# Distance products of relative attention on four row tiles of 32 rows instead of two of 64

## The chip, the cores and the metric

The kernel runs on one core of a Trainium2 chip. The metric is the device time of one execution in microseconds (us), given as the median of several runs. All arithmetic is f32. TensorE is PE below (its weight loads PEld), VectorE DVE, ScalarE ACT, GpSimd POOL, and SyncE, which issues most transfers, SP.

## What is computed

A small vision transformer: 32 images of 37 tokens (36 patches and a class token), width 256, 16 heads of 16, two layers, each an attention block, a second attention block and a mixture of eight experts. The change lies in the first attention block of the first layer, whose scores have two relative terms:

```
q, k, v = heads(x @ Wq + bq), heads(x @ Wk + bk), heads(x @ Wv + bv)
scores  = einsum('bhqd,bhkd->bhqk', q, k)
dist_idx = arange(S)[:, None] - arange(S)[None, :] + M - 1
pos_emb  = dist_emb[dist_idx]                       # [l, r, d]
rel_q   = einsum('bhld,lrd->bhlr', q, pos_emb)
rel_k   = einsum('bhrd,lrd->bhlr', k, pos_emb)
probs   = softmax((scores + rel_q + rel_k) / sqrt(16))
```

With 37 tokens there are 73 distances. So each query and each key, in each head, is multiplied with 73 vectors of 16 numbers (the distance products), and the terms are then picked along diagonals.

## The kernel before

The images go through in 11 groups of three (111 tokens, `TOK`). The first layer's two attention blocks, `rel` (`a1`) and `causal` (`a2`), are written as a software pipeline: turn `n` of `first_layer` does block `rel` of group `n`, the end of `rel` of group `n-1`, block `causal` of group `n-3` and its end for `n-4`. Each engine has its own `first_layer`, in a fixed order written out by hand, with semaphores between engines. Turns 0 to 3 and the last ones are written out, turns 4 to 10 are a loop. `after(...)` is a wait that the first turns leave out. The distance products are in turns 0 to 10.

On PE a turn's middle reads: `project` (L565, queries and keys of `rel`), `output` of `causal` (L629), `distances` (L662), `contexts` of `rel` (L609), `rows_T0` (L672), `project_values` (L576), and so on. On ACT it reads: `queries_keys` (L1068 and L1072 write `kT` and `qT` with the bias), `distances(n, (0, 1, 2))` (L1124), `exps` of `causal` (L1089), `spread_queries` (L1084), `copy_three` (L1039, writes `x3`, three copies of the input that `project_values` needs; it waits for the contexts, whose probabilities lie in the same buffer), `distances(n, (3,))`, `ctx_out` (L1104).

The distance products multiply `kT` and `qT` (128 rows of head and dimension, in two column blocks `c`, 111 tokens) with a table `relk` or `relq`. A table has a block for each head in a row tile, with zeros elsewhere, so that one matmul with 64 rows gives four heads. PE can work with the upper and the lower 64 rows as two row tiles (`g`), which write to different PSUM banks. The 73 distances of four heads of two blocks (8 columns each, 584) don't fit in a bank of 512, so each product is cut in two parts, 37 and 36 distances. That makes four parts `u` per turn (k first, then q), each of four matmuls (two `c`, two `g`), with banks

```
DISTANCE_BANKS = (4, 6, 0, 4)
```

(part `u` uses that bank and the next). Part 3 uses banks 4 and 5 again, so PE waits ahead of it until ACT has evicted part 0 (`pe.wait_ge(s_qe, 4 * n + 1)`). An f32 matmul is run, and recorded, as two passes, each with its own weight load.

ACT evicts each part from its two banks to `qe` in SBUF (L1124, shown as `sb_mid`), ordered by distance and head. SP then writes k's products to scratch memory when two evictions are done, and q's when four are done (L453), and reads both back along diagonals (L472). POOL adds the two (L2040) and DVE adds them to the scores (L1406).

Queries and keys are laid out by halves (`by_half` in `_layout`): the rows 0 to 63 of both column blocks hold heads 0 to 7, the others 8 to 15. The scores (`scores`, L587) use two row tiles also, with `kB`, the keys spread over four columns by `head_of_row`, in all three blocks that have softmax scores (`rel`, `causal`, and `gqa` of the second layer): 33 times 12 matmuls.

## Time and profile before

| | us |
|---|---|
| median of 3 runs | 1066.73 (1063.72 to 1068.28) |
| the profiled execution | 1067.69 |
| its span | 1066.0 |
| PE busy in the span | 898.1 (84%) |
| DVE, ACT, POOL busy | 488.5, 357.8, 239.9 |
| granted clock of TensorE, mean | 0.898 of full |

The profile is of one execution. Its span runs from the first to the last instruction; 1.7 us of the execution's time lie around it. The first layer's attention blocks take about the first third, its experts the next, and the second layer the rest. Busy times of PE count an instruction until its modelled end; matmuls are pipelined, so starts tell the pace better than durations. The granted clock is 1.00 at 2.4 GHz and 0.50 at 1.2 GHz, and values between are means over a stretch.

### The profile page before, as it was taken

What the parts mean: (1) busy time and instruction counts of PE and PEld (TensorE: products, weight loads), DVE (VectorE), ACT (ScalarE), POOL (GpSimd) and SP (SyncE); (2) the same over time, 40 slices, a digit from 0 to 9 for tenths busy, and PEclk for the clock granted to TensorE, in tenths of its full rate; (3) what the DMA queues carried; (4) which work ended last, traced back from release to release, by engine and by line L of the source; (5) the groups of instructions that cost most, each with busy time, mean ns of one, the idle gap of its engine ahead of it and who ended that gap; (6) DMA issues with size and microseconds to landing.
All of it is one profiled execution on the core that took longest, in us unless ns stands there. A gap on an engine that the chain in (4) does not pass through costs nothing.

```text
span 1066.0 us, 17822 instructions
## 1 busy us (share of the span) xinstructions
PE 898.1 (84%) x6072; PEld 704.7 (66%) x6073; DVE 488.5 (46%) x1205; ACT 357.8 (34%) x841; POOL 239.9 (23%) x374
## 2 busy tenths in 40 slices
PE   5577999999998777979979796999999988799920
PEld 3455788887786553868868654778888775377710
DVE  3333677777776453010111113677677654211135
ACT  0223555555554220222222421464554541021100
POOL 0121222222221134000000012232332113500075
PEclk9789999999997677899989997999999986899965
DMA  5844444434430222042142540000000001234431
GB/s 208 253 143 122 109 123 121 121 96 121 121 84 2 84 79 63 30 140 89 39 166 71 182 144 26 10 18 9 13 13 6 1 2 34 75 123 154 153 89 52
DMA packets 74673, 92.95 MB, mean 87 GB/s; under 512 B 53160, under 2 KB 58712, under 8 KB 71844
## 3 DMA queue, kind: packets, MB, share of 16 engines
q1 hardware_dynamic: 68948, 65.87, 21.0%
q0 software_dynamic: 5376, 12.87, 3.9%
q10 hardware_dynamic: 304, 13.63, 3.5%
q8 instruction: 26, 0.43, 0.2%
q14 instruction: 19, 0.16, 0.1%
HBM read 68.76 MB, written 38.39 MB: 101 GB/s over the span
## 4 chain that ended last, share of the span: by engine, by line
PE 62%; DVE 12%; issue 9%; DMA 6%; ACT 5%; POOL 3%; SPq 2%; DVEq 1%; POOLq 0%; ACTq 0%
PE banks L565 7%; PE banks L828 6%; PE banks L816 6%; PE banks L576 5%; PE banks L587 4%; PE banks L868 4%; PE banks L609 4%; PE banks L876 3%; PE banks L629 3%; PE banks L914 3%; PE banks L638 2%; PE banks L598 2%; PE banks L939 2%; PE banks L620 2%; PE banks L549 1%
## 5 line engine op out<-in xcount | busy, mean ns | idle before, releaser
L828 PE MATMUL banks<-sb_x_T,sb_w_up 128*128 128x256 f32 (+1 forms) x448 | 100.4, 359 | 15.0 <-issue 15.0
L1237 ACT ACTIVATE sb_mid<-banks,sb_b_up 128x256 f32<-128x256 f32 x112 | 52.8, 474 | 142.0 <-PE banks L828 142.0
L828 PEld LDWEIGHTS banks<-sb_x_T,sb_w_up 128*128 128x128 f32 x448 | 80.9, 200 | 28.9 <-issue 18.7
L816 PE MATMUL banks<-sb_w_dn,sb_mid 128*128 128x256 f32 x368 | 97.0, 384 | 0.0
L1811 DVE TENSOR_SCALAR sb_x_T<-banks,sb_cols 128x256 f32<-128x256 f32 x30 | 14.9, 538 | 159.8 <-issue 150.1
L816 PEld LDWEIGHTS banks<-sb_w_dn,sb_mid 128*128 128x128 f32 x368 | 67.3, 192 | 7.4
L549 PE MATMUL banks<-sb_mats 128*128 128x512 f32 (+1 forms) x142 | 68.9, 631 | 0.0
L576 PE MATMUL banks<-sb_mats,sb_causal_pT 128*111 128x256 f32 x264 | 64.6, 396 | 0.0
L576 PEld LDWEIGHTS banks<-sb_mats,sb_causal_pT 128*111 128x111 f32 x264 | 47.4, 184 | 12.2 <-issue 1.7
L2097 POOL DMA_DIRECT2D XS_dram<-sb_y_rows x14 | 10.1, 719 | 200.4 <-DVE sb_y_rows L1825 200.4
L2073 POOL DMA_INDIRECT XS_dram<-sb_SRC,sb_slot x44 | 42.2, 960 | 40.9 <-issue 40.9
L565 PE MATMUL banks<-sb_causal_xT,sb_mats 128*128 128x111 f32 x352 | 49.6, 300 | 1.5 <-ACT sb_causal_xT L1049 1.0
L549 PEld LDWEIGHTS banks<-sb_mats 128*128 128x128 f32 x142 | 30.2, 217 | 30.5 <-issue 29.3
L565 PEld LDWEIGHTS banks<-sb_causal_xT,sb_mats 128*128 128x128 f32 x352 | 46.0, 211 | 3.3 <-issue 1.1
L587 PE MATMUL banks<-sb_causal_kB,sb_causal_qM 64*111 64x148 f32 x528 | 40.4, 301 | 6.3 <-DVE sb_causal_kB L1387 4.1
L868 PE MATMUL banks<-sb_x_T,sb_w_up 128*128 128x384 f32 x128 | 44.4, 502 | 1.2 <-DVE sb_x_T L1838 1.2
L1247 ACT ACTIVATE sb_mid<-banks 128x384 f32<-128x384 f32 x32 | 15.7, 491 | 85.9 <-PE banks L868 85.9
L876 PE MATMUL banks<-sb_w_dn,sb_mid 128*128 128x256 f32 x192 | 43.9, 379 | 0.0
L587 PEld LDWEIGHTS banks<-sb_causal_kB,sb_causal_qM 64*111 64x111 f32 x528 | 35.2, 178 | 11.1 <-issue 7.6
L1838 DVE COPY sb_x_T<-banks 128x768 f32<-128x768 f32 x8 | 7.7, 957 | 74.9 <-PE banks L856 74.9
L876 PEld LDWEIGHTS banks<-sb_w_dn,sb_mid 128*128 128x128 f32 x192 | 35.9, 190 | 6.3
L609 PE MATMUL banks<-sb_causal_vB,sb_causal_pT 111*37 111x48 f32 (+1 forms) x792 | 37.6, 219 | 1.6 <-ACT sb_causal_pT L1099 1.4
(299 smaller groups left out, 1810.5 us busy)
## 6 DMA issues: line engine op xcount, KB each, us to landing
sb_w_up<-in_e_w SPq DMA_DIRECT2D x8, 1024.0 KB, 5.3
sb_w_dn<-in_e_w SPq DMA_DIRECT2D x8, 1024.0 KB, 7.6
scratch_k<-sb_mid SPq DMA_DIRECT2D x11, 511.0 KB, 3.3
scratch_q<-sb_mid SPq DMA_DIRECT2D x11, 511.0 KB, 3.5
sb_w_up<-in_g_w SPq DMA_DIRECT2D x8, 512.0 KB, 4.4
sb_w_dn<-in_g_w SPq DMA_DIRECT2D x8, 512.0 KB, 5.2
sb_x_rows<-XS_dram SPq DMA_DIRECT2D x15, 256.0 KB, 2.8
sb_x_rows<-in_xT SPq DMA_DIRECT2D x11, 333.0 KB, 2.9
```

The source lines that it names most:

```text
L549: nc.tensor.matmul(free[:, 0:wide_], dense[:, 0:128], dense[:, 0:wide_], start=True, stop=True)
L565: last = nc.tensor.matmul(dst[:, m * TOK:(m + 1) * TOK], mat(f"{p}_W{w}", c, m * 128, (m + 1) * 128), L["xT"][:, c, :], start=(c == 0), st ...
L576: last = nc.tensor.matmul(dst, L["x3"][:, c, j, :], mat(f"{p}_Wv", c), start=(c == 0), stop=(c == CT - 1))
L587: last = nc.tensor.matmul(dst[:, :, c * HQ:(c + 1) * HQ], L["qM"][rows_, c, j, :], L["kB"][rows_, c, j * SEQ:(j + 1) * SEQ, :], start=(j = ...
L609: last = nc.tensor.matmul(L["c_psum"][j // 2][top:top + SEQ, at:at + h * HD], L["pT"][0:h * SEQ, t, j * SEQ:(j + 1) * SEQ], L["vB"][0:h * ...
L629: last = nc.tensor.matmul(L["o_psum"][0:TOK, 0:E], L["cT"][:, c, :], mat(f"{p}_Wo", c), start=(c == 0), stop=(c == CT - 1))
L816: return nc.tensor.matmul(bank[5 + t][:, 0:E], mid[:, f, t * TILE:(t + 1) * TILE], w_dn[b][:, f * E:(f + 1) * E], start=(f == 0), stop=(f ...
L828: last = nc.tensor.matmul(bank[f % RING][:, 0:n * TILE], w_up[b][:, at:at + 128], x_T[:, c, 0:n * TILE], start=(c == 0), stop=(c == CT - 1))
L868: last = nc.tensor.matmul(bank[f % RING][:, 0:CHUNK], w_up[b][:, at:at + 128], x_T[:, c, :], start=(c == 0), stop=(c == CT - 1))
L876: last = nc.tensor.matmul(bank[6 + t // 2][:, t % 2 * E:(t % 2 + 1) * E], mid[:, f, t * TILE:(t + 1) * TILE], w_dn[b][:, f * E:(f + 1) * E ...
L1237: nc.scalar.activation(mids[0][:, f, :], bank[f % RING][:, 0:STEP], ACT.Gelu, bias=b_up[b][:, f:f + 1])\
L2073: pool.indirect_dma_start(out=M["XS"], out_offset=bass.IndirectOffsetOnAxis(ap=slot[:, at:at + 1], axis=0), in_=SRC_pad[:, g * E:(g + 1) * ...
```

## The change

Queries and keys of the three blocks with softmax scores are laid out by quarters: 32 rows of a column block hold two heads, and a quarter of both column blocks holds heads `4g` to `4g+3`. The distance products use four row tiles of 32 rows, each with a table for two heads (`[128, 73, 2]` instead of `[128, 73, 4]`). A tile's output for both column blocks is 73 x 4 = 292 columns, so it fits in one bank and there are no parts: k takes four banks (4, 5, 6, 7) in eight matmuls, then q takes four (0, 1, 4, 5) in eight. PE signals `s_qe_psum` once for k and once for q (before, four times). All of PE's waits for a product stand ahead of its first matmul; so the wait for the eviction of banks 4 and 5, which was ahead of the last part, is now ahead of all of q's. ACT still evicts two banks at a time, four times a turn, now two tiles each; the first two evictions wait for all of k, the third and fourth for all of q. `qe` has the same contents as before.

The scores keep two row tiles of 64 rows. Their output order changes so that columns stand by head again: runs of two columns instead of four. Weights and biases of queries and keys, and the tables, are reordered on the way in.

The first `distances` is PE's, the second ACT's.

```diff
-REL_CUTS = (0, 37, 73)
+QUARTERS = 4
+ROWS32 = 128 // QUARTERS
+H32 = ROWS32 // HD
...
-        relq = sb("relq", [128, REL, HQ])
-        relk = sb("relk", [128, REL, HQ])
+        relq = sb("relq", [128, REL, H32])
+        relk = sb("relk", [128, REL, H32])
...
+        DIST = CT * H32
...
             def scores(L, n):
...
-                            dst = banks8[0:TOK, L["first"] + g, 0:SEQ * HC].rearrange("p (k h) -> p k h", h=HC)
+                            dst = banks8[0:TOK, L["first"] + g, 0:SEQ * HC].rearrange("p (k t c h) -> p c k t h", t=2, c=CT, h=H32)
...
-                            last = nc.tensor.matmul(dst[:, :, c * HQ:(c + 1) * HQ], L["qM"][rows_, c, j, :],
+                            last = nc.tensor.matmul(dst[:, c], L["qM"][rows_, c, j, :],
...
             def distances(n):
 
                 for i, (x, table) in enumerate(((a1["kT"], relk), (a1["qT"], relq))):
-                    for part in range(2):
-                        u = 2 * i + part
-                        lo, hi = REL_CUTS[part], REL_CUTS[part + 1]
-                        if u == 0:
-                            pe.wait_ge(a1["s_kT"], CT * (n + 1))
-                            after(pe, a1["s_pT"], n)
-                            after(pe, a2["s_shifted"], n - 2)
-                        if u == 1:
-                            after(pe, a2["s_vB"], n - 2)
-                        if u == 2:
-                            pe.wait_ge(a1["s_qT"], n + 1)
-                        if u == 3:
-                            pe.wait_ge(s_qe, 4 * n + 1)
-                        for c in range(CT):
-                            for g in range(HALVES):
-                                dst = banks8[0:TOK, DISTANCE_BANKS[u] + g, 0:(hi - lo) * HC]
-                                rows_ = slice(g * ROWS64, (g + 1) * ROWS64)
-                                last = nc.tensor.matmul(
-                                    dst.rearrange("p (r h) -> p r h", h=HC)[:, :, c * HQ:(c + 1) * HQ],
-                                    x[rows_, c, :], table[rows_, lo:hi, :], start=(c == 0), stop=(c == CT - 1),
-                                    skip_group_check=True)
-                        last.then_inc(s_qe_psum, 1)
+                    if i == 0:
+                        pe.wait_ge(a1["s_kT"], CT * (n + 1))
+                        after(pe, a1["s_pT"], n)
+                        after(pe, a2["s_shifted"], n - 2)
+                        after(pe, a2["s_vB"], n - 2)
+                    else:
+                        pe.wait_ge(a1["s_qT"], n + 1)
+                        pe.wait_ge(s_qe, 4 * n + 1)
+                    for c in range(CT):
+                        for g in range(QUARTERS):
+                            at = DISTANCE_BANKS[2 * i + g // 2] + g % 2
+                            rows_ = slice(g * ROWS32, (g + 1) * ROWS32)
+                            last = nc.tensor.matmul(
+                                banks8[0:TOK, at, 0:REL * DIST].rearrange("p (r h) -> p r h", h=DIST)
+                                [:, :, c * H32:(c + 1) * H32],
+                                x[rows_, c, :], table[rows_, :, :], start=(c == 0), stop=(c == CT - 1),
+                                skip_group_check=True)
+                    last.then_inc(s_qe_psum, 1)
...
             def distances(n, parts):
                 for u in parts:
-                    i, part = 1 - u // 2, u % 2
-                    lo, hi = REL_CUTS[part], REL_CUTS[part + 1]
+                    i, pair = 1 - u // 2, u % 2
                     at = DISTANCE_BANKS[u]
-                    act.wait_ge(s_qe_psum, 4 * n + u + 1)
-                    if part == 0:
+                    act.wait_ge(s_qe_psum, 2 * n + u // 2 + 1)
+                    if pair == 0:
                         after(act, s_qe_out[i], 16 * n, 16 * GROUPS)
                     nc.scalar.activation(
-                        qe[:, i, lo * HEADS:hi * HEADS].rearrange("p (r g h) -> p g r h", g=HALVES, h=HC),
-                        banks8[0:TOK, at:at + HALVES, 0:(hi - lo) * HC]
-                        .rearrange("p g (r h) -> p g r h", h=HC), ACT.Copy).then_inc(s_qe, 1)
+                        qe[:, i, :].rearrange("p (r t g h) -> p t g r h", t=HALVES, g=2, h=DIST)[:, pair],
+                        banks8[0:TOK, at:at + 2, 0:REL * DIST].rearrange("p g (r h) -> p g r h", h=DIST), ACT.Copy)                        .then_inc(s_qe, 1)
```

PE's order in a turn of the loop, from the end of `output` to the contexts (`waits` names the tile or semaphore waited for; `x3` counts matmuls that follow). Before:

```order
L629 MATMUL banks<-sb_mats,sb_causal_cT 111x256
L649 REGISTER_ALU
L662 MATMUL banks<-sb_relk,sb_rel_kT 111x37x4 [waits causal_shifted,rel_pT,rel_kT]
L662 MATMUL banks<-sb_relk,sb_rel_kT 111x37x4 x3
L662 MATMUL banks<-sb_relk,sb_rel_kT 111x36x4 [waits causal_vB]
L662 MATMUL banks<-sb_relk,sb_rel_kT 111x36x4 x3
L662 MATMUL banks<-sb_relq,sb_rel_qT 111x37x4 [waits rel_qT]
L662 MATMUL banks<-sb_relq,sb_rel_qT 111x37x4 x3
L657 ISA
L662 MATMUL banks<-sb_relq,sb_rel_qT 111x36x4 [waits s_qe]
L662 MATMUL banks<-sb_relq,sb_rel_qT 111x36x4 x3
```

In the changed kernel:

```order
L632 MATMUL banks<-sb_mats,sb_causal_cT 111x256
L649 REGISTER_ALU
L660 MATMUL banks<-sb_relk,sb_rel_kT 111x73x2 [waits causal_shifted,causal_vB,rel_pT,rel_kT]
L660 MATMUL banks<-sb_relk,sb_rel_kT 111x73x2 x7
L655 ISA [waits rel_qT]
L660 MATMUL banks<-sb_relq,sb_rel_qT 111x73x2 [waits s_qe]
L660 MATMUL banks<-sb_relq,sb_rel_qT 111x73x2 x7
```

The number of matmuls is 16 in both. The wait for `s_qe` moved from the last four to ahead of all eight of q.

ACT's order in the same turn, from the first eviction to the last. Before:

```order
L1124 ACTIVATE sb_mid<-banks 111x2x37x8 [waits s_qe_out1]
L1121 REGISTER_ALU
L1124 ACTIVATE sb_mid<-banks 111x2x36x8 [waits s_qe_psum]
L1121 REGISTER_ALU
L1124 ACTIVATE sb_mid<-banks 111x2x37x8 [waits s_qe_out0,s_qe_psum]
L1089 ACTIVATE sb_causal_pr<-sb_causal_sc 111x2x37x8 [waits causal_shifted]
L1084 ACTIVATE sb_rel_qM<-sb_rel_qT 128x2x3x37 [waits rel_qT]
L1039 ACTIVATE sb_rel_pT<-banks 128x666 [waits rel_c_psum]
```

In the changed kernel:

```order
L1122 ACTIVATE sb_mid<-banks 111x2x73x4 [waits s_qe_out1]
L1122 ACTIVATE sb_mid<-banks 111x2x73x4 [waits s_qe_psum]
L1119 REGISTER_ALU
L1122 ACTIVATE sb_mid<-banks 111x2x73x4 [waits s_qe_out0,s_qe_psum]
L1088 ACTIVATE sb_causal_pr<-sb_causal_sc 111x2x37x8 [waits causal_shifted]
L1083 ACTIVATE sb_rel_qM<-sb_rel_qT 128x2x3x37 [waits rel_qT]
L1038 ACTIVATE sb_rel_pT<-banks 128x666 [waits rel_c_psum]
```

The order on ACT is the same; what the `s_qe_psum` of each eviction stands for has changed, as told above. DVE, POOL and SP keep their orders.

## Rows read from the trace of the kernel before

**Rows 1.** The page: span, and TensorE's granted clock in 40 slices (9 is 90% or more).

```profile
span 1066.0 us, 17822 instructions
...
PEclk9789999999997677899989997999999986899965
```

**Rows 2.** Stretches by turn: busy us of each engine (instructions), granted clock, DMA share, GB/s.

```profile
52.60:81.30 28.70, 20.43 (x152) 16.89 (x152) 10.84 (x26) 8.17 (x20) 5.34 (x10) 0.81 0.48 144
113.90:141.00 27.10, 26.27 (x258) 21.45 (x258) 17.95 (x38) 13.55 (x36) 5.52 (x10) 1.00 0.45 121
168.40:195.80 27.40, 26.95 (x265) 22.03 (x264) 21.16 (x45) 14.66 (x40) 7.14 (x13) 1.00 0.43 118
```

**Rows 3.** The chain of waits, 195.8 to 217.8 us: start, duration, what (count).

```profile
195.83 0.71 PE banks L662 x8
...
196.65 0.05 ACT sb_mid L1124
...
197.21 1.20 ACT sb_mid L1124 x2
198.41 1.12 ACT sb_causal_pr L1089
199.54 0.19 ACT sb_rel_qM L1084
199.72 0.61 ACT sb_rel_pT L1039
...
200.38 2.84 PE banks L576 x12
...
215.25 2.59 PE banks L576 x12
```

**Rows 4.** Timeline of PE: start, duration, instructions; the last row is the next turn.

```profile
195.76 1.25 PE L662 MATMUL banks<-sb_relk,sb_rel_kT 64*111 64x148 f32 x16
196.85 1.27 PE L662 MATMUL banks<-sb_relq,sb_rel_qT 64*111 64x148 f32 x16
198.05 1.52 PE L609 MATMUL banks<-sb_rel_vB,sb_rel_pT 111*37 111x48 f32 x36
...
223.16 1.25 PE L662 MATMUL banks<-sb_relk,sb_rel_kT 64*111 64x148 f32 x16
```

**Rows 5.** Timeline of ACT in the same turn.

```profile
196.65 1.76 ACT L1124 ACTIVATE sb_mid<-banks 111x592 f32<-111x592 f32 x3 [0.56 <-PE banks L662]
198.29 1.25 ACT L1089 ACTIVATE sb_causal_pr<-sb_causal_sc 111x592 f32<-111x592 f32 x1
...
199.60 0.73 ACT L1039 ACTIVATE sb_rel_pT<-banks 128x666 f32<-128x666 f32 x1
```

**Rows 6.** Timeline of ACT in turn 1, idle time and its releaser in brackets.

```profile
54.00 0.66 ACT L1124 ACTIVATE sb_mid<-banks 111x592 f32<-111x592 f32 x1 [0.94 <-PE banks L662]
54.96 0.65 ACT L1124 ACTIVATE sb_mid<-banks 111x576 f32<-111x576 f32 x1 [0.30 <-PE banks L662]
```

**Rows 7.** Timeline of SP in turn 0, the queue of the scratch transfers.

```profile
28.53 0.33 SPq L453 DMA_DIRECT2D scratch_k<-sb_mid  x1
30.52 0.32 SPq L453 DMA_DIRECT2D scratch_q<-sb_mid  x1
31.88 3.79 SPq L472 DMA_DIRECT2D sb_mid<-scratch_k  x6
```

**Rows 8.** Timeline of ACT in turn 2.

```profile
85.04 0.73 ACT L1039 ACTIVATE sb_rel_pT<-banks 128x666 f32<-128x666 f32 x1 [0.91 <-PE banks L609]
```

**Rows 9.** Timeline of PE at the start, the first work on tokens.

```profile
14.50 2.84 PE L638 MATMUL banks<-sb_wtok,sb_x_rows 128*111 128x256 f32 x12 [1.78 <-DMA sb_rows<-in_rows]
```

**Rows 10.** The stretch in which the first tables load.

```profile
2.00:14.50 12.50, 6.76 (x8) 2.52 (x9) 6.38 (x5) 0.00 (x0) 0.39 (x1) 1.00 1.01 372
```

**Rows 11.** Stretches inside turn 6, and behind the last turn.

```profile
197.30:200.40 3.10, 2.66 (x51) 2.01 (x47) 2.19 (x7) 3.10 (x7) 1.57 (x3) 1.00 0.51 163
328.70:333.00 4.30, 2.06 (x39) 1.45 (x37) 3.49 (x8) 1.69 (x3) 1.24 (x3) 1.00 0.00 0
333.00:337.00 4.00, 3.44 (x17) 2.67 (x17) 2.12 (x4) 1.75 (x6) 0.27 (x1) 0.50 0.00 0
```

**Rows 12.** Timeline of PE in turn 1, the passes for q.

```profile
54.70 2.06 PE L662 MATMUL banks<-sb_relq,sb_rel_qT 64*111 64x148 f32 x16
```

14 lines of the change are left out of this document (7 added, 7 removed).

## The prediction

> **What bounds the kernel now.** I read the page for the shape of the run: a span of 1066.0 us with TensorE's granted clock mostly at its upper level [rows 1]. Then the stretches by turn. The distance products stand only in the first of the two layers, in a loop of 11 turns (T0 is the start of a turn's first distance pass). From the fourth turn on (113.9 us) PE is busy 26.3 to 27.0 us of 27.4, at the full clock (1.00); in turn 1 it is busy 20.4 of 28.7 us, and part of that at the lower of its two clocks [rows 2]. So eight turns look bound by PE, and one would expect any matmul time saved there to be saved in full.
>
> The chain of waits for one such turn says otherwise exactly where the change is made [rows 3]. It runs through PE until the first eight distance passes (195.83), then leaves PE: ACT's three evictions (196.65, 197.21), the exponentials of the other block (198.41), the spread of the queries and the copy of x3 (199.72), and only at 200.38 is it back on PE, with the value projection L576. For 3.7 us ACT sets the end, not PE.
>
> The timelines of PE and ACT give the distances within the turn [rows 4, 5], with T0 = 195.76:
> - PE's 16 passes for k start at T0, the 16 for q at T0+1.09, the contexts L609 at T0+2.29. (An f32 matmul is recorded as two passes; a block has eight matmuls.)
> - ACT's first eviction starts at T0+0.89. Three of them take 1.76 us and one takes 0.67 by itself [rows 5, 6], so they follow each other by 0.55 and the third starts at T0+2.00.
> - The copy L1039 starts at 199.60, T0+3.84, ends at 200.33, and PE's L576 starts 0.05 later, at T0+4.62. The contexts end at 199.57, so the copy has two releasers that arrive nearly together: ACT's own queue and PE's contexts.
>
> **The change, part by part.**
>
> 1. *Four tiles instead of two.* Now a pass of 256 columns on the whole array takes 0.216 us (12 in 2.59, [rows 3]), which makes 0.125 us for 148 columns, while 16 distance passes start within 1.09 us, 0.068 each [rows 4]. So two row tiles run side by side. The number of passes stays 32 per turn and their columns stay (148 and 144 become 146). If four tiles run side by side, 16 passes are four rounds of 0.125, as the 8 passes of a part are today. I expect that: each tile has its own rows, weights and PSUM bank, as the two have now. The k block then ends where its first part ends today and ACT's first eviction stays at T0+0.89. The other bound is no more overlap than today: the 16 passes last 1.09 and the eviction starts 0.54 later, at T0+1.43. I take the first, which lies nearest to the rows of two tiles.
>
>    TensorE: Matmul & The Clock Gate (the Trainium skill), section Measured speedup vs the span model, has 3.07 times for four row tiles, not 4. By it a block takes 16 x 0.125 / 3.07 = 0.65 instead of 0.55, both blocks make ACT's third eviction 0.2 later, and the sum below would be 1.6 us higher. No run here shows it yet.
>
> 2. *The wait for the bank moves ahead of all q passes.* The q block now uses banks 0, 1 and 4, 5 in one go, and 4 and 5 must have been evicted, so `s_qe` is waited for before its first pass; today only its second half waits. The eviction starts at T0+0.89, takes 0.67, hands over in 0.05: q starts at T0+1.61 instead of T0+1.09. Queued behind it on PE are all 16 q passes and the contexts. The q block takes 0.55 and, with the 0.11 between the q block's end and the contexts today (T0+2.18 to T0+2.29), the contexts start at T0+2.27: no change. The matmul time saved (twice 0.54) is spent on waiting.
>
> 3. *ACT's third eviction waits for all of q.* Today it only needs the first half of q and follows the second without a gap. Now it starts 0.89 after the q block's start: 1.61 + 0.89 = T0+2.50, against T0+2.00. Queued behind it on ACT are the exponentials, the spread and the copy L1039, which follow each other without a gap [rows 3, 5]; the copy is PE's releaser. So L576 starts 0.50 later, and from there to the next T0 the chain stays on PE, with all other engines fed from it. That is +0.50 in each of the turns 3 to 10: 8 x 0.50 = **+4.0 us**. Bounds of this term per turn: 0, were the copy released by the contexts alone, and +1.58 with no added overlap (below).
>
> 4. *The evictions.* 592 and 576 elements become 584 each; they read runs of 4 instead of a whole row and write runs of 4 instead of 8. I price this at nothing: the elements are the same and the inner run is still 16 bytes. The exponentials L1089, of 592 elements with single elements written, take 1.25 us instead of 0.67 [rows 5], so short runs do cost somewhere; the upper bound is that every eviction costs 1.25, which delays q by 0.58 and the queue behind the third by as much again: +1.2 a turn, 9 us in eight. I take zero, since the run stays four times as long as there.
>
> 5. *Turns 0 to 2.* In turn 0 the chain goes on with the scratch transfer of k, which leaves after the second eviction (28.53), unchanged; q's (30.52) is issued 1.4 us before the reads of k start at 31.88, so that its delay of 0.5 is hidden [rows 7]. In a full turn q's transfer also leaves 0.5 later, but so does all PE work behind L576, which its scores meet again. Turn 1 runs the distances at the lower clock: ACT's second eviction waits 0.30 us for PE and starts 0.96 after the first [rows 6]. With the whole k block done at once it follows by 0.56: k's transfer leaves 0.4 us earlier, **-0.4 us**. In turn 2 there are no exponentials yet and the copy waits 0.91 us for the contexts [rows 8], which don't move: 0.
>
> 6. *Smaller tables.* The two tables shrink from 146 KB to 73 KB each and stand ahead of the last load for which PE waits until 14.50 [rows 9]. At the 372 GB/s of that stretch [rows 10] 146 KB are 0.4 us: **-0.4 us** (bounds 0 and -0.4: they may just leave room).
>
> 7. *Scores in the new order.* Same passes, columns and rows; only the output runs are two elements instead of four. Nothing, if PE's writes don't mind (a rival below).
>
> Sum: +4.0 - 0.4 - 0.4 = +3.2 us. The profiled execution took 1067.69 us (span 1066.0 and 1.7 around it), so it would become 1070.9; the median of the runs is 0.96 lower, 1066.73, so the forecast is **1069.9 us**, +0.3%. A measurement of this kernel tells a change of about 0.5% (5.3 us) from none, so this counts as the same.
>
> **Rivals.**
>
> - *No added overlap (slower).* The four tiles share something and run two at a time. First eviction T0+1.43, q from 1.43+0.72 = T0+2.15, third eviction at 2.15+1.43 = T0+3.58: +1.58 per turn, 8 turns 12.6. The contexts start at T0+3.35, +1.1 in turn 2; turn 0 +0.5, turn 1 about +1.0 (its passes are at the lower clock), tables -0.4. Together +14.8: 1081.5. For it: nothing here shows four tiles. Against it: two tiles overlap fully. It decides against the change as soon as a block lasts over 0.68 us: the third eviction is then 0.76 later, and 8 x 0.76 - 0.8 is 5.3 us. Chance 0.09.
> - *The clock (slower).* PE gains idle time around the distances, 1.0 us between the blocks and 0.5 more ahead of L576, with small tiles between. Today PE is busy 2.66 of 3.10 us there and keeps 2.4 GHz; behind the last turns it was busy 2.06 of 4.30 us before the clock fell to 1.2 GHz [rows 11]. The changed turn lies between these two. At the lower clock the same 16 passes take 2.06 instead of 1.27 us [rows 12, 4]: whatever a drop covers lasts twice as long, and what comes next is L576 with 2.84 us. If half of that is caught, a drop costs 1.4 us; two to four such turns give 1073 to 1076, all eight 1081. Chance 0.12.
> - *Short runs slow PE's writes (slower).* Scores and distances then stream at the pace of one tile: the 24 passes of a score block take 1.7 us longer, 33 times, +56: 1126. Against it: runs of four with gaps already stream at full pace [rows 3, 4]. Advanced Engine Details and Errata (the Trainium skill), section PSUM Cachelines, says that any non-contiguous pattern slows matmuls and that two elements should stand together; the rows of today disagree with the first half. Chance 0.03.
> - *The saved passes count (faster).* If neither the new wait nor the third eviction were on the path, 1.09 us per turn would be saved, 12 us in 11 turns: 1055. For it: PE is the busiest engine. Against it: the chain. Chance 0.05.
>
> **How the numbers follow.** Forecast 0.71, of it 0.64 within 0.5%, 0.06 above and 0.01 below (the three runs shown already differ by 0.4%). The clock 0.12, of it 0.11 above. No overlap 0.09 and short runs 0.03, all above. Saved passes 0.05, below. That makes faster 0.06, same 0.65, slower 0.29. The range goes from 1064.5 (no delay of the copy, -0.8, and the runs' scatter) to 1081 (most of the clock's cases and the lower half of no overlap); left out are 0.06 below and some 0.09 above.
>
> **What would show it.** In the profile after: 16 k passes within about 0.75 us instead of 1.25; PE idle about 1.0 us ahead of the q passes with ACT's eviction as releaser; ACT idle 0.4 us ahead of the third eviction, with PE as releaser; L576 at T0+5.1 and its idle time 0.9 instead of 0.41; turns 27.9 us apart instead of 27.4; the granted clock 1.00 in turns 3 to 10. Wrong would be: blocks as long as now, turns still 27.4 us apart or shorter, evictions much over 0.67 us, or the score passes L587 (24 in 1.77 us now) slower.

## The result, and the profile after

| | before | after |
|---|---|---|
| median of 4 runs, us | 1067.51 (1063.72 to 1068.66) | 1077.84 (1073.84 to 1078.77) |
| the profiled execution | 1067.69 | 1073.84 |
| its span | 1066.0 | 1072.2 |
| PE busy | 898.1 | 889.2 |

The ratio is 1.0096, 95% interval 1.006 to 1.0132. A repeat beside the experiments gave 1.0083 (1.0051 to 1.0115). So the change makes the kernel slower by 0.8 to 1.0%, although PE is busy 9 us less. The forecast was 1069.9, and the measured 1077.84 lies in the range, some 8 us above the forecast. The forecast called this "the same", since it took 0.5% (5.3 us) as the least change that can be told from none; by that measure of its own the kernel came out slower. Ratios leave out the few slow runs (over 1.5% above the fastest of the same kernel), medians do not; among the variants below this matters only for e6, which had three of them among twelve.

The page of the changed kernel, its span and TensorE's granted clock in 40 slices (compare [rows 1]):

```profile
span 1072.2 us, 17820 instructions
...
PEclk8688799999999676898999998899999997899965
```

Turn 6 of the changed kernel, PE's timeline. T0 is the start of the first distance pass, here 203.59 (compare [rows 4]):

```profile
203.59 0.77 PE L660 MATMUL banks<-sb_relk,sb_rel_kT 32*111 32x146 f32 x16
205.22 0.77 PE L660 MATMUL banks<-sb_relq,sb_rel_qT 32*111 32x146 f32 x16 [0.86 <-ACT sb_mid L1122]
205.91 1.52 PE L612 MATMUL banks<-sb_rel_vB,sb_rel_pT 111*37 111x48 f32 x36
207.42 0.38 PE L671 MATMUL banks<-sb_ident,sb_causal_work 111*128 111x111 f32 x2
208.70 0.69 PE L579 MATMUL banks<-sb_mats,sb_rel_pT 128*111 128x256 f32 x2 [0.90 <-ACT sb_rel_pT L1038]
```

The 16 passes of k take 0.77 us instead of 1.25 (a block's duration runs to the end of its last pass). PE then idles 0.86 us for ACT's eviction. q starts at T0+1.63, the contexts at T0+2.32, and the value projection (L579, formerly L576) at T0+5.11. Its idle time is 0.90 us, where before it was 0.41.

ACT in the same turn (compare [rows 5]):

```profile
204.51 1.20 ACT L1122 ACTIVATE sb_mid<-banks 111x584 f32<-111x584 f32 x2 [0.59 <-PE banks L660]
206.05 0.66 ACT L1122 ACTIVATE sb_mid<-banks 111x584 f32<-111x584 f32 x1 [0.34 <-PE banks L660]
206.60 1.25 ACT L1088 ACTIVATE sb_causal_pr<-sb_causal_sc 111x592 f32<-111x592 f32 x1
207.65 0.39 ACT L1083 ACTIVATE sb_rel_qM<-sb_rel_qT 128x222 f32<-128x222 f32 x1
207.93 0.71 ACT L1038 ACTIVATE sb_rel_pT<-banks 128x666 f32<-128x666 f32 x1
```

The third eviction no longer follows the second: ACT idles 0.34 us for PE and starts it at T0+2.46, and everything queued behind it is late by the same amount. That is the mechanism that the prediction named. It explains the full turns and nothing else, as the windows by turn show. Before, turns 2 and 4 (turns 3 and 5 stand in [rows 2]):

```profile
81.30:113.90 32.60, 24.84 (x206) 20.72 (x206) 15.86 (x36) 11.10 (x29) 6.15 (x11) 0.90 0.36 100
...
141.00:168.40 27.40, 26.95 (x265) 22.03 (x264) 20.22 (x45) 14.71 (x40) 7.21 (x13) 1.00 0.45 119
```

After, the same turns 2 to 4, in the same columns (length, busy PE, PEld, DVE, ACT, POOL, then the granted clock, the DMA share and GB/s):

```profile
83.80:117.90 34.10, 27.62 (x204) 22.13 (x204) 15.97 (x36) 10.93 (x28) 6.16 (x11) 0.80 0.36 96
117.90:147.80 29.90, 28.17 (x256) 22.47 (x256) 19.00 (x38) 13.89 (x36) 5.53 (x10) 0.89 0.41 109
147.80:175.70 27.90, 26.13 (x263) 21.05 (x262) 20.04 (x45) 14.83 (x40) 7.17 (x13) 1.00 0.43 116
```

From turn 4 on the clock is 1.00 and the turns are 27.87 us apart instead of 27.39: +0.48 a turn, 2.8 us in six turns. In turn 3 the clock is 0.89 instead of 1.00, and that turn alone is 2.8 us longer; turn 2, at 0.80 instead of 0.90, is 1.5 us longer. The first T0 comes 1.6 us later, with a clock of 0.63 instead of 0.86 in the 12 to 14 us ahead of it. Those stand before any distance product, and over the 14 profiles of all kernels the first T0 lies between 25.7 and 30.4 us, so this part can't be put down to the change. Turn 0 is 1.6 us longer and turn 1 0.6 shorter. When turn 10 starts, the changed kernel is 9.7 us behind (315.0 against 305.3), at the end of the span 6.2; the later stages give 3.5 us back in this pair of profiles. From the start of turn 10 to the end the 14 profiles need 752.6 to 760.7 us, and the kernel before has the longest of them, so the 3.5 us are within that scatter.

The profiled execution is the fastest of the four runs, at a mean clock of 0.897; the other three had 0.888 to 0.892. A second profile, of the repeat, fell on a run with 0.891. There turns 1 to 3 were all long, with the full turns unchanged (turns 1, 2, 3 and 6):

```profile
53.90:84.50 30.60, 21.70 (x153) 16.92 (x154) 12.03 (x26) 8.03 (x20) 5.39 (x10) 0.72 0.45 136
84.50:118.60 34.10, 25.83 (x204) 20.38 (x205) 15.92 (x36) 11.36 (x29) 6.17 (x11) 0.85 0.36 96
118.60:149.70 31.10, 29.42 (x260) 23.37 (x260) 18.97 (x38) 13.50 (x35) 5.53 (x10) 0.84 0.38 105
205.80:233.70 27.90, 26.15 (x267) 21.11 (x266) 21.22 (x45) 14.80 (x40) 7.14 (x13) 1.00 0.43 116
```

So two theories stand side by side. **Theory 1**: ACT's third eviction waits for all of q, and that costs 0.47 us in each full turn (turns 4 to 9, in which the work is the same from turn to turn). **Theory 2**: PE's new idle time lets the clock fall more often, mostly in the first turns. The rivals are a cost of the tiles, of the layout, or of the output order itself.

### The profile page after: what moved, and what is told of

Same layout as the page of the kernel before. It is cut to its first block, busy times and chain, and to the rows that moved or that the text cites. A ratio compares the mean times of both kernels' runs of the same rounds, so it can differ in the third digit from the quotient of the medians.

```text
span 1072.2 us, 17820 instructions
## 1 busy us (share of the span) xinstructions
PE 889.2 (83%) x6072; PEld 693.3 (65%) x6073; DVE 489.5 (46%) x1205; ACT 358.1 (33%) x841; POOL 239.5 (22%) x374
## 4 chain that ended last, share of the span: by engine, by line
PE 61%; DVE 12%; issue 11%; ACT 5%; POOL 4%; DMA 4%; SPq 1%; DVEq 1%; POOLq 0%; ACTq 0%
PE banks L568 7%; PE banks L827 6%; PE banks L815 6%; PE banks L579 5%; PE banks L590 4%; PE banks L612 4%; PE banks L867 4%; PE banks L875 3%; PE banks L632 3%; PE banks L913 3%; PE banks L641 2%; PE banks L601 2%; PE banks L660 2%; PE banks L938 2%; POOL XS_dram L2070 1%
## 5 line engine op out<-in xcount | busy, mean ns | idle before, releaser
L827 PEld LDWEIGHTS banks<-sb_x_T,sb_w_up 128*128 128x128 f32 x448 | 79.7, 197 | 30.4 <-issue 20.7
L579 PE MATMUL banks<-sb_mats,sb_causal_pT 128*111 128x256 f32 x264 | 64.0, 394 | 0.0
L579 PEld LDWEIGHTS banks<-sb_mats,sb_causal_pT 128*111 128x111 f32 x264 | 46.8, 181 | 11.9 <-issue 1.7
L579 PE MATMUL banks<-sb_mats,sb_rel_pT 128*111 128x256 f32 x132 | 37.0, 438 | 10.3 <-ACT sb_rel_pT L1038 10.3
```

Of the source, the lines that this page charges most:

```text
L579: last = nc.tensor.matmul(dst, L["x3"][:, c, j, :], mat(f"{p}_Wv", c), start=(c == 0), stop=(c == CT - 1))
L827: last = nc.tensor.matmul(bank[f % RING][:, 0:n * TILE], w_up[b][:, at:at + 128], x_T[:, c, 0:n * TILE], start=(c == 0), stop=(c == CT - 1))
```

## The experiments

Each kernel was timed beside the kernel before. The table has the lengths of turn 2, turn 3 and the full turns (from one T0 to the next, in the one profiled execution), then the mean over all its runs of the granted clock, the median, and the ratio. The row "before" is the one timed with e1 to e4; its median was 1067.82 with the repeat and e5 to e7, 1067.17 with e8 and e9, and 1066.46 with e10 and e11. So kernels of different groups are best compared by their ratios. The mean clock of the kernel before was 0.901 to 0.903 in all groups.

| kernel | turn 2 | turn 3 | full | clock | us | ratio (95%) |
|---|---|---|---|---|---|---|
| before | 32.57 | 27.12 | 27.39 | 0.903 | 1066.61 | 1 |
| changed kernel, repeat | 34.14 | 31.05 | 27.86 | 0.892 | 1076.63 | 1.0083 (1.0051 to 1.0115) |
| e1: q in pairs | 33.59 | 29.86 | 27.41 | 0.898 | 1068.26 | 1.0013 (0.9986 to 1.0041) |
| e2: before, early wait | 31.56 | 29.21 | 27.89 | 0.904 | 1071.02 | 1.0032 (1.0005 to 1.0059) |
| e3: filler | 33.65 | 29.47 | 28.00 | 0.905 | 1071.57 | 1.0029 (0.9998 to 1.0059) |
| e4: exponentials first | 33.75 | 31.06 | 27.45 | 0.892 | 1073.00 | 1.0045 (1.0017 to 1.0074) |
| e5: before, new order only | 32.28 | 27.12 | 27.39 | 0.904 | 1065.93 | 0.9986 (0.9963 to 1.0009) |
| e6: contexts between | 32.62 | 32.41 | 26.91 | 0.893 | 1074.79 | 1.0053 (1.002 to 1.0086) |
| e7: pairs and filler | 32.61 | 31.33 | 27.53 | 0.901 | 1067.55 | 0.9998 (0.9976 to 1.002) |
| e8: e6 and filler | 32.42 | 32.80 | 27.05 | 0.899 | 1071.15 | 1.0046 (1.0017 to 1.0074) |
| e9: e4 and filler | 31.23 | 27.37 | 27.55 | 0.903 | 1067.92 | 1.0008 (0.9979 to 1.0038) |
| e10: e8, late transfer | 30.09 | 27.08 | 27.05 | 0.904 | 1057.76 | 0.9925 (0.9897 to 0.9953) |
| e11: before, late transfer | 26.39 | 27.12 | 27.39 | 0.902 | 1060.97 | 0.9958 (0.9936 to 0.9979) |

### The changed kernel again

> The changed kernel itself once more, with more runs and a second profile, to have its ratio in the same session as the experiments. Theory 1 (ACT's third eviction, +0.47 us a turn, as the run with the early wait has shown it) alone: 1.003 to 1.004 of the kernel before, like that run (1.0032). Theories 1 and 2 (the clock also falls more often): 1.007 to 1.011, with a mean granted clock of 0.888 to 0.893 over the runs, against 0.903 of the kernel before, and in the profile two or more stretches at the lower clock in turns 1 to 3 that are not at the same places as in the first profile, each with a turn of 29 us or more.

Measured: 1.0083, mean clock 0.892 over its six runs (0.883 to 0.898), which is theories 1 and 2 together. Theory 1 alone would be the 1.0032 of e2. In its profile turns 1, 2 and 3 had a clock of 0.72, 0.85 and 0.84 (first profile: 0.88, 0.80 and 0.89), so the low stretches moved, as expected.

### e2: the wait alone, in the kernel before

```diff
                         if u == 2:
                             pe.wait_ge(a1["s_qT"], n + 1)
-                        if u == 3:
                             pe.wait_ge(s_qe, 4 * n + 1)
```

> The kernel before with one line changed: PE's wait for the first eviction stands ahead of the third part of the distances instead of the fourth; two row tiles of 64 as before. Theory 1: the q parts start at T0+1.61 instead of T0+1.09, ACT's third eviction at T0+1.61+0.89 = T0+2.50, and as the q parts keep their 1.09 us the contexts start 0.5 us later too: L576 0.5 us later in each of the full turns, turns 27.9 us apart, and the time 4 to 6 us above the kernel before. Theory 2: PE stays busier here than in the changed kernel (the idle stretch is 0.5 us and not 1.0), so the clock stays 1.00 in turns 3 to 10 and the time is at most 4 us above the kernel before; were the clock the only price, no difference.

Turn 6 of this kernel on PE and ACT, T0 = 197.76:

```profile
197.76 1.25 PE L661 MATMUL banks<-sb_relk,sb_rel_kT 64*111 64x148 f32 x16
199.37 1.25 PE L661 MATMUL banks<-sb_relq,sb_rel_qT 64*111 64x148 f32 x16 [0.36 <-ACT sb_mid L1123]
200.55 1.52 PE L609 MATMUL banks<-sb_rel_vB,sb_rel_pT 111*37 111x48 f32 x36
```

```profile
198.65 1.20 ACT L1123 ACTIVATE sb_mid<-banks 111x592 f32<-111x592 f32 x2 [0.56 <-PE banks L661]
200.17 0.66 ACT L1123 ACTIVATE sb_mid<-banks 111x592 f32<-111x592 f32 x1 [0.32 <-PE banks L661]
...
202.10 0.73 ACT L1038 ACTIVATE sb_rel_pT<-banks 128x666 f32<-128x666 f32 x1
```

Two old tiles and one moved wait give q at T0+1.61, the third eviction at T0+2.41 and turns of 27.89 us, the changed kernel's 27.86 within 0.03. The time is 4.4 us above before (1.0032), with an unchanged mean clock (0.904). So the moved wait has the price that theory 1 gives it, some 4 us of the change's 9 to 10. The third eviction came 0.09 us earlier than expected, and the turn is as long all the same; where the 0.09 went isn't shown.

By itself e2 doesn't tell ACT's third eviction from PE's contexts. With the old tiles the contexts are 0.5 us late as well (T0+2.79) and end at T0+4.31, just as ACT's queue reaches the copy (T0+4.34). In the changed kernel they start at T0+2.32 and end at T0+3.84, half a microsecond ahead of it. e4 below, which leaves PE's order alone, tells the two apart. One expectation was missed: turn 3 had a clock of 0.94 in the profile, not 1.00, and took 29.21 us; turn 2 had 1.00.

### e1: the q block in two pairs

```diff
-                        pe.wait_ge(s_qe, 4 * n + 1)
-                    for c in range(CT):
-                        for g in range(QUARTERS):
+                    for tiles in ((0, 1, 2, 3),) if i == 0 else ((0, 1), (2, 3)):
+                        if i == 1 and tiles[0] == 2:
+                            pe.wait_ge(s_qe, 4 * n + 1)
+                        for c in range(CT):
+                            for g in tiles:
...
-                    act.wait_ge(s_qe_psum, 2 * n + u // 2 + 1)
+                    act.wait_ge(s_qe_psum, 3 * n + (1, 1, 2, 3)[u])
```

> The changed kernel, with the q block in two pairs of tiles that are signalled apart; only the second pair waits for the eviction of banks 4 and 5, and ACT's third eviction needs the first pair alone. Theory 1 (ACT's third eviction, which waits for all of q, costs 0.47 us in each full turn): the third eviction starts near T0+2.0 instead of T0+2.46, L579 near T0+4.62 instead of T0+5.10, turns 27.4 us apart instead of 27.86, and PE loses the idle stretch of 1.0 us; the time is that of the kernel before less the tables' 0.4 to 0.8 us, so 1066 to 1067. Theory 2 (the time is lost by the lower clock that the idle stretch brings in turns 2 and 3, and the 0.47 us a turn are mostly hidden elsewhere): turns stay near 27.8 us where the clock is full, turns 2 and 3 get back the 2 us that they lost. Rival: the four tiles themselves or the layout cost time (start-up, scores): then the time stays near 1073 to 1078 although the turns are 27.4 us apart.

PE and ACT in turn 6, T0 = 197.48:

```profile
197.48 0.76 PE L662 MATMUL banks<-sb_relk,sb_rel_kT 32*111 32x146 f32 x16
198.06 0.66 PE L662 MATMUL banks<-sb_relq,sb_rel_qT 32*111 32x146 f32 x8
199.10 0.75 PE L662 MATMUL banks<-sb_relq,sb_rel_qT 32*111 32x146 f32 x8 [0.37 <-ACT sb_mid L1124]
```

```profile
198.39 1.75 ACT L1124 ACTIVATE sb_mid<-banks 111x584 f32<-111x584 f32 x3 [0.58 <-PE banks L662]
```

ACT's three evictions follow each other again (three in 1.75, as in [rows 5]) and the full turns are back at 27.41. All of theory 1's cost is gone, with the four tiles kept. The time is 1.0013, with 1 in its interval; the 1.6 us between the medians, at a clock of 0.898 instead of 0.903, are not told from none.

### e3: the same idle time, filled

`hold_clock` is the kernel's own helper for idle matmuls that nobody reads.

```diff
                         pe.wait_ge(a1["s_qT"], n + 1)
+                        hold_clock(bank[0], 2)
                         pe.wait_ge(s_qe, 4 * n + 1)
```

> The changed kernel, with one idle matmul of 512 columns (two passes, 0.86 us at the full clock) put into PE's idle stretch between the k and the q block; its result is read by nobody. Theory 1 alone: nothing is gained; turns stay 27.86 us apart and the time stays that of the changed kernel, 1074 to 1078. Theory 2: the granted clock is 1.00 in turns 2 and 3, whose copy ends near T0+4.35 in turn 3 instead of T0+4.88, and the time is 2 to 6 us below the changed kernel's, 1071 to 1073, still with turns of 27.86 us. If the matmul at the lower clock (1.7 us) delays the q block in turns 0 and 1, up to 1 us each is lost again.

```profile
201.95 0.77 PE L661 MATMUL banks<-sb_relk,sb_rel_kT 32*111 32x146 f32 x16
202.65 1.13 PE L552 MATMUL banks<-sb_mats 128*128 128x512 f32 x2
203.70 0.77 PE L661 MATMUL banks<-sb_relq,sb_rel_qT 32*111 32x146 f32 x16
```

The filler ends a little late: q starts at T0+1.75 and the turns are 28.00 instead of 27.86 us apart, 1 us more in all. Still the kernel takes 1071.57 us, 5.1 less than the changed kernel; by the ratios the gain is 0.0054, and from their two intervals an estimate for it is 0.001 to 0.010. Its mean clock is 0.905 instead of 0.892: the lowest of its 12 runs and the highest of the changed kernel's 6 are both 0.898. An edit that only adds work to PE, and shortens nothing, can gain in this kernel by the clock alone. So theory 2 holds too: the idle time costs some 5 to 6 us through the clock, though that size is known only to within 5 us either way. The point on the turns was only half met. In the profile the clock was 0.95 and 0.94 in turns 2 and 3, not 1.00 (changed kernel: 0.80 and 0.89), and turn 3's copy started at T0+4.42, for T0+4.35 expected (T0+4.88 in the changed kernel; all three are starts of the copy, though the expectation says end).

As a check by another way: a straight line through the 35 runs of the kernel before that belong to e1 to e4, time against mean clock, falls by 6.1 us per 0.01. The clock's 0.0095 between before (0.9012) and the repeat (0.8917) are 5.8 us by it, and 3.0 us of the medians' difference of 8.8 are left, which is about theory 1's share. A line through runs of one kernel doesn't prove that the clock makes the time, so this supports e3 and doesn't replace it.

### e4 and e9: ACT's order, without and with the filler

```diff
-                    distances(n, (0, 1, 2))
+                    distances(n, (0, 1))
                 if f3:
                     exps(a2, n - 3)
                 if r0:
+                    distances(n, (2,))
                     spread_queries(a1, n)
```

> The changed kernel with ACT's order changed: two evictions, then the exponentials of the other block, then the third eviction, the spread of the queries and the copy. PE's code is unchanged, so it has the same idle stretch ahead of the q block. Theory 1: ACT no longer idles ahead of the third eviction; the queue up to the copy has 0.4 us less idle time, L579 starts near T0+4.65 and the turns are 27.4 to 27.5 us apart; time 3 to 4 us below the changed kernel. Theory 2: the clock still falls in turns 2 and 3 (PE's idle stretch is still there), so 2 us or more of the difference to the kernel before remain. Rival (PE is the bound and ACT's queue does not matter): turns stay 27.86 us apart.

```profile
202.50 1.21 ACT L1122 ACTIVATE sb_mid<-banks 111x584 f32<-111x584 f32 x2 [0.58 <-PE banks L660]
203.59 1.25 ACT L1088 ACTIVATE sb_causal_pr<-sb_causal_sc 111x592 f32<-111x592 f32 x1
204.62 0.70 ACT L1122 ACTIVATE sb_mid<-banks 111x584 f32<-111x584 f32 x1
205.21 0.38 ACT L1083 ACTIVATE sb_rel_qM<-sb_rel_qT 128x222 f32<-128x222 f32 x1
205.49 0.72 ACT L1038 ACTIVATE sb_rel_pT<-banks 128x666 f32<-128x666 f32 x1
```

On PE nothing has moved: q starts at T0+1.62, for 1.63, and the contexts at T0+2.32.

```profile
203.91 1.52 PE L612 MATMUL banks<-sb_rel_vB,sb_rel_pT 111*37 111x48 f32 x36
```

No gap is left in ACT's queue, and the turns are 27.45 us apart. So it is ACT's queue, and not PE's q block or contexts, that made them 27.87. The time is 3.6 us below the changed kernel's, theory 1's share; by the ratios it is 0.0038, and an estimate from the two intervals reaches from about nothing to 0.008, so it is the length of the turns that carries this reading. The clock stays at 0.892, as PE's idle time is all there, and so does the rest.

e9 has this edit and e3's filler.

> The fourth corner of a square: the changed kernel (1.0083, clock 0.892), with the filler (1.0029, 0.905), with ACT's exponentials ahead of the third eviction (1.0045, 0.892), and now with both edits. Were theory 1 and theory 2 two independent terms, of about -0.0038 and -0.0054, the ratio is 0.999 plus up to 0.001 for the filler's own 0.14 us a turn: 0.998 to 1.001, turns 27.45 to 27.6 us apart and a mean clock of 0.900 to 0.905. Were there a third price (start-up, layout), it stays above 1.002.

1.0008, clock 0.903, turns of 27.55 us. The square is complete: from 1.0083, the filler alone takes 0.0054, the order alone 0.0038, both together 0.0075 of a sum of 0.0092, which the intervals (0.003 each side) don't tell from it. So the two costs add up as far as can be told. What both edits leave, 1.0008 with an upper end of 1.0038, has room for no third cost of much over 4 us.

### e7: pairs and half a filler

```diff
                         pe.wait_ge(a1["s_qT"], n + 1)
+                        hold_clock(bank[0], 1)
```

> The changed kernel with the q block in two pairs of tiles as in the run with pairs, and one idle matmul of 256 columns (0.43 us at the full clock) ahead of the first pair, read by nobody. The run with pairs had turns of 27.41 us and yet 1.0013, at a mean clock of 0.898 against 0.903. If its rest of 2 us is the clock (theory 2): the mean clock comes to 0.903 or more and the ratio to 0.998 to 1.000, with the same turns of 27.41 us. If the rest comes from elsewhere (start-up, layout): the ratio stays 1.001 to 1.002 whatever the clock does.

0.9998, in the range expected, but with a clock of 0.901, below the 0.903 expected. This points to the clock for e1's rest, but the intervals of 1.0013 and 0.9998 overlap, and it is not settled. The filler costs 0.12 us a turn here, too (27.53). Its profiled execution is the slowest of its 12 runs (1074.91 at 0.889), so its turns 2 and 3 in the table are not typical.

### e5: layout and output order alone

The kernel before, with two row tiles of 64 and four parts. Only `by_half` is by quarters, and scores and distances are written in runs of two.

```diff
-                            dst = banks8[0:TOK, L["first"] + g, 0:SEQ * HC].rearrange("p (k h) -> p k h", h=HC)
+                            dst = banks8[0:TOK, L["first"] + g, 0:SEQ * HC].rearrange("p (k t c h) -> p c k t h", t=2, c=CT, h=2)
...
-                                    dst.rearrange("p (r h) -> p r h", h=HC)[:, :, c * HQ:(c + 1) * HQ],
+                                    dst.rearrange("p (r t c h) -> p c r t h", t=2, c=CT, h=2)[:, c],
...
-        heads = w.reshape(w.shape[:-1] + (HALVES, CT, HQ, HD))
+        heads = w.reshape(w.shape[:-1] + (4, CT, 2, HD))
```

> The kernel before with the layout by quarters alone: scores and distances are written in runs of two columns by PE, the distances still on two row tiles of 64 in four parts with the old tables and waits. If the new order of PE's output costs nothing: score passes 24 in 1.77 us, turns 27.4 us apart, ratio 0.998 to 1.002. If PE's writes in runs of two are slower: score passes over 1.8 us for 24 and a ratio above 1.003.

0.9986 with 1 in the interval, turns of 27.39 us, and 24 score passes in 1.77 us as before. The order costs nothing that can be measured. Advanced Engine Details and Errata (the Trainium skill), section PSUM Cachelines, would have any such pattern slow the matmuls; this run does not show it. The other half of that section, that two elements should stand together, is kept here, and nothing tests it.

### e6 and e8: other work in the gap, and a surprise

e6 puts the contexts into PE's idle time, the value projection right behind the q block, and the copy ahead of the third eviction on ACT.

```diff
-                        pe.wait_ge(s_qe, 4 * n + 1)
+                        pe.wait_ge(s_qe, 4 * n + 2)
...
                 if r0:
-                    distances(n)
+                    distances(n, 0)
                 if r1:
-                    after(pe, s_qe, 4 * n + 2, 4 * GROUPS)
+                    after(pe, s_qe, 4 * n + 1, 4 * GROUPS)
                     after(pe, a2["s_vB"], n - 2)
                     contexts(a1, n - 1)
+                if r0:
+                    distances(n, 1)
+                    project_values(a1, n, "a")
...
-                if r0:
-                    project_values(a1, n, "a")
...
-                    if pair == 0:
+                    if u in (1, 2):
...
-                    distances(n, (0, 1, 2))
+                    distances(n, (1, 0))
...
-                    spread_queries(a1, n)
                     after(act, a1["s_c_psum"], n)
                     copy_three(a1, n)
+                    distances(n, (2,))
+                    spread_queries(a1, n)
                     distances(n, (3,))
```

> The changed kernel with PE's idle stretch filled by work that is due: contexts of the group before between the k and the q block, the value projection right behind the q block; ACT evicts two banks, the exponentials and the copy of x3 come next, then the third eviction. Theory 1: neither the wait of the q block nor the third eviction is ahead of the copy any more; turns are 26.6 to 27.0 us apart and the time is 4 to 7 us below the kernel before. Theory 2: with PE busy again the mean granted clock over the runs is at least that of the kernel before (0.903). Rival (PE's other releasers take over: scores that wait for the spread keys or queries): turns stay at 27.4 us.

The full turns are 26.91 us apart, in the range expected and 0.48 better than before. Yet the time is 1.0053, at a clock of 0.893, where a time below the kernel before and a clock of at least 0.903 were expected: a clear miss of both. Turns 2 to 4 are long (windows of turns 3 and 4):

```profile
115.50:147.90 32.40, 27.33 (x260) 21.96 (x260) 17.66 (x38) 13.94 (x35) 5.50 (x10) 0.95 0.37 101
147.90:177.70 29.80, 28.94 (x266) 23.36 (x266) 21.35 (x45) 14.68 (x38) 7.19 (x13) 0.89 0.41 109
```

The contexts wait for an eviction too, so that PE still idles 0.86 us behind the k block. e8 fills that:

```diff
                     last.then_inc(s_qe_psum, 1)
+                    if i == 0:
+                        hold_clock(bank[0], 2)
```

> The version with the contexts between the blocks, whose full turns were 26.92 us apart, and yet 1.0053 at a mean clock of 0.893: one idle matmul of 512 columns (0.86 us) is put behind the k block, where PE idles 0.86 us for ACT's eviction. Theory 2: the mean clock comes to 0.900 or more, and the time to 1062 to 1067, below or equal to the kernel before, with turns still 26.9 to 27.0 us apart. Rival (the other order of the first turns costs the time, not the clock): the time stays 1072 to 1076.

The clock rose to 0.899 and the time fell only to 1071.15, above the 1062 to 1067 of theory 2 and just below the rival's 1072 to 1076. Turn 4 (145.90 to 178.30) had the full clock and was still 32.4 us long, the next one 27.0:

```profile
145.90:178.30 32.40, 27.30 (x268) 21.53 (x268) 19.98 (x45) 15.00 (x38) 7.16 (x13) 1.00 0.37 100
178.30:205.30 27.00, 26.87 (x264) 21.41 (x264) 20.05 (x45) 14.65 (x38) 7.11 (x13) 1.00 0.43 119
```

So it is not the clock. The waits of turn 4 name a transfer:

```profile
POOL sb_mid L2041 <- DMA sb_mid<-scratch_q: 7.1, 1, 7.1
DVE sb_rel_sc L1407 <- POOL sb_mid L2041: 7.0, 1, 7.0
ACT sb_rel_pr L1091 <- DVE sb_rel_sc L1409: 6.1, 1, 6.1
```

In turn 5 POOL waits 1.4 us for the same transfer. The timelines of SP and of ACT's DMA issues show what differs. Turn 4:

```profile
156.07 2.68 SPq L475 DMA_DIRECT2D sb_mid<-scratch_q  x6
157.90 0.77 ACTq L1161 DMA_DIRECT2D XS_dram<-in_c_spare  x1
```

Turn 5:

```profile
188.41 2.10 SPq L475 DMA_DIRECT2D sb_mid<-scratch_q  x6
190.25 0.76 ACTq L1161 DMA_DIRECT2D XS_dram<-in_c_spare  x1
```

ACT starts the turns 3 to 10 of its program with a transfer that empties slots of the experts' scratch memory (`empty_slots`); in the full turns that point comes some 12 us behind PE's T0 of the turn before. In the DMA view of this stretch it is the one queue with few large packets, 30 of them with 1.31 MB:

```profile
q10 hardware_dynamic: 30, 1.31, 13.2%
```

In turn 4 the last of the six reads was issued at 158.35, 0.45 us behind that transfer, and POOL's sum could start only at 165.30. In turn 5 it was issued 0.05 us ahead of it, and the sum started 5.7 us earlier in its turn (T0+13.7 for T0+19.4). **Theory 3**: a read of q issued behind that transfer lands 5 to 6 us late and makes a turn of 27 us one of 32. The kernel before pays this in its own turn 2: there the transfer is issued at 89.66, the reads of q from 91.62 on, and it is their issuing that takes 7.95 us instead of 2.10:

```profile
91.62 7.95 SPq L472 DMA_DIRECT2D sb_mid<-scratch_q  x6
```

The other profiles agree. In six turns the last read of q was issued 0.45 to 1.71 us behind the transfer: turns 3 and 4 of e8, turn 3 of e6, and turn 2 of the changed kernel (both profiles) and of e4. There POOL's sum began 6.9 to 7.6 us behind that issue. In the turns 3 to 8 in which it was issued ahead of the transfer, or at most 0.06 us behind it, the sum began 1.6 to 3.6 us behind it. So the changed kernel pays for the transfer in its turn 2 as the kernel before does. The sum began at T0+18.3 to T0+21.2 in turn 2 of all kernels but e10 and e11, and turn 2 is therefore no measure of the clock alone.

### e10 and e11: the transfer issued later

```diff
-                if zeros is not None:
-                    empty_slots(zeros)
...
                 if r1:
                     exps(a1, n - 1)
+                if zeros is not None:
+                    empty_slots(zeros)
```

This is put into e8 for e10, and into the kernel before for e11. The exponentials need the reads, so once they are done the reads have landed.

> The version with the contexts between and the filler missed (1.0046): its full turns 5 to 9 were 27.05 us apart, but turns 2, 3 and 4 took 32.4 to 32.8 us, with the sum on POOL waiting 7 us for the reads of q's products. In those turns the last read was issued after ACT's transfer XS_dram<-in_c_spare of 1.3 MB (T0+12.40 against 11.46, 12.45 against 11.99), in turns 5 to 9 before it (11.94 against 11.99). Here that transfer is issued later on ACT, behind the exponentials of the relative block, when the reads have landed. Theory 3 (a read issued behind that transfer lands 5 to 6 us late): turns 3 and 4 take 27 to 28 us and turn 2 about 28; the time is 13 to 15 us below that of the version without the move, so 1056 to 1060, ratio 0.989 to 0.993, faster than both kernels. Rival (the clock or the first turns' own waits make them long): turns 2 to 4 stay over 31 us and the time over 1068.

> The kernel before with only that transfer moved, as a control of theory 3: in its turn 2 the reads of q are issued at T0+10.33 to 17.97, behind the transfer (8.37), and the turn takes 32.57 us; in turns 3 to 9 the last read (11.4 to 11.6) is ahead of it (11.9 to 12.3). Theory 3: turn 2 takes about 28 us, the others 27.4 as before, and the time is 4 to 5 us less: ratio 0.995 to 0.996. Rival: no difference, as turn 2 is long for another reason.

Both times came out as expected (0.9925 for 0.989 to 0.993, 0.9958 for 0.995 to 0.996). e10, turns 3 and 4:

```profile
112.90:140.00 27.10, 26.64 (x262) 20.86 (x262) 17.67 (x38) 14.01 (x35) 5.52 (x10) 1.00 0.44 121
140.00:167.10 27.10, 26.95 (x264) 21.42 (x265) 19.89 (x45) 14.75 (x38) 7.15 (x13) 1.00 0.43 120
```

1057.76 us, 13.4 less than e8 (1.0046 to 0.9925 by the ratios) and 0.75% faster than the kernel before. Its turn 2 stayed at 30.1 us, for 28 expected, at a clock of 0.84. e11 took 1060.97, 5.5 us below before. Its turn 2, at the full clock where before it had 0.90:

```profile
80.30:106.60 26.30, 22.38 (x204) 18.35 (x204) 15.77 (x36) 11.23 (x29) 6.42 (x11) 1.00 0.45 124
```

It was expected at 28 us; a part of that gain may come from the clock, as PE waits less. e10's full turns are 27.05 us long, e11's 27.39. The medians are 3.2 us apart, but the intervals of the ratios overlap, so the times don't tell the two kernels apart. Nor is it shown that the shorter turn is the four tiles' gain: e10 also has the contexts, the value projection and the copy moved, and no run has those moves with the old tiles.

## Why the prediction was right, and where it was short

The sum had the mechanism of the full turns right, nearly to the hundredth. That the time lies in the range is another matter: the range reached up to 1081 for the sake of the clock's and the tiles' rivals, and the forecast itself was to lie within 0.5% of the kernel before.

1. *Four tiles.* Right to within 0.04 us. In e1 the q block starts at T0+0.58 to 0.59, right behind the 16 passes of k, where 0.55 was expected and 1.08 to 1.09 is what the kernel before needs. TensorE: Matmul & The Clock Gate (the Trainium skill), section Measured speedup vs the span model, has 3.07 times for four row tiles (with 512 columns), by which the estimate would have been 0.65; the measurement lies between that and full overlap, 0.50 by four rounds of 0.125. ACT's first eviction starts at T0+0.92, for 0.89.
2. *The wait for the bank.* q at T0+1.63 for 1.61, contexts at T0+2.32 for 2.27. e2 shows that the wait by itself, with the old tiles, makes the turn as long.
3. *The third eviction.* T0+2.46 for 2.50, L579 at T0+5.11 for 5.1, turns of 27.87 us for 27.9. In e1, e2 and e4 it moves, and the turn follows; e1 and e2 move PE's q block too, e4 alone leaves PE's order as it is. The term of 0.50 a turn measured 0.47 to 0.48. This term was sized rightly for turns 4 to 9; in turn 3 it can't be told from the clock's part.
4. *Evictions.* 0.66 us each, no dearer.
5. *Turns 0 to 2.* The -0.4 of turn 1 can't be checked: the turn was 28.1 us long in one profile (clock 0.88) and 30.6 in the other (0.72). The rows of turn 2 were read for what the copy waits for; that the turn was 32.6 us long for another reason (theory 3) was not seen, though its row stood beside the others.
6. *Tables.* The first L641 starts at 14.05 instead of 14.50 [rows 9], which looks like the 0.4 us that was worked out:

```profile
14.05 4.31 PE L641 MATMUL banks<-sb_wtok,sb_x_rows 128*111 128x256 f32 x11 [1.90 <-DMA sb_rows<-in_rows]
```

But with the old tables it starts at 13.98 in e2, 14.10 in e11 and 16.51 in e5, and with the new ones between 13.59 and 14.40 in the other profiles. The scatter is larger than the term, so the agreement is luck, and no run shows that the tables are worth -0.4 us.

7. *Order of the scores.* Nothing, as e5 shows; 24 score passes take 1.77 us in the timeline of the changed kernel, as before.

**The step that failed** is the clause under "What would show it": "the granted clock 1.00 in turns 3 to 10", and with it the place of the clock among the rivals. It was a separate case of 0.12, with four turns caught at most 1076. The forecast's mechanism and the clock's came together, since both hang on the same new idle time: +3 to 4 us by the one (e2, e4) and some +5 to 6 by the other (e3) are the measured 9 to 10. The mean clock of all runs was 0.892 where the kernel before had 0.901 to 0.903. Its price per turn was too small as well. Turn 3 alone lost 2.3 us (2.8 less the 0.5 of its mechanism) in the first profile and 3.4 in the second, where 1.4 was reckoned. And the places were wrong: turns 4 to 9 kept the full clock in both profiles, new idle time and all. Turn 3, which had been busy 26.3 of 27.1 us at the full clock, fell to 0.89 and 0.84, and the turns ahead of it, where PE waited already, were at a lower clock for a part of their time with or without the change. The rows of turn 1 at 20.4 busy of 28.7 us, part of it at the lower clock [rows 2], had pointed there.

Still open: how much of e1's and e7's difference is the clock, and why turns 4 to 9 keep the full clock with the same idle time in which turn 3 loses it. The kernel before itself differs by 13.5 us among the runs timed with e1 to e4 (1057.45 to 1071.00), so the lengths of single turns at a lower clock, which come from one execution, show where time goes and not how much on average.

## What to carry to other kernels

Where a change takes work off an engine that is not on the chain there, the time saved turns into waiting. On TensorE that waiting had a price of its own here, through the clock, and it fell in the stages where the engine waited already and in the turn right behind them: look there first. Signals and waits should stay as fine as before when work is merged: signalling the q block's tiles in two pairs, and waiting for the bank only ahead of the second, gave back nearly all of the 0.47 us a turn (27.41 for 27.39). And when a turn with less work is longer than its neighbour (32.6 us with 206 matmuls recorded, beside 27.1 with 258), ask why before costing any edit; here moving one large transfer behind small reads made the kernel before 0.42% faster. It made e8 1.2% faster, which is more than the 0.8 to 1.0% that the change had cost.

## What was not expected of the hardware

- Idle matmuls made the changed kernel faster: 5.1 us (1076.63 to 1071.57; 1.0083 to 1.0029), though each full turn became 0.14 us longer.
- Six reads of which the last was issued 0.05 us ahead of a 1.3 MB transfer landed in time; with 0.45 us behind it, the sum that needs them waited 7.1 us instead of 1.4. In the control, moving that transfer alone was worth 0.42% (0.21 to 0.64%).
- In e1 four row tiles of 32 rows run 16 f32 passes of 146 columns in 0.58 to 0.59 us, against 1.08 to 1.09 for two tiles of 64: some 1.85 times the pace.
